# A transformer layer over small graphs on eight cores: the order of the first loads, and three moves in the instruction queues of VectorE and ScalarE

## The chip, the cores and the metric

One Trainium2 chip, all 8 cores, each with the same program on its own 16 of the 128 graphs (64 nodes each) and its own copy of the weights; the cores exchange nothing. The metric is the device time of one execution in microseconds, that of the slowest core. The kernel before takes 296.14 us (median of 3 runs, 295.82 to 296.17).

## The reference

```python
def _layernorm(x, g, b, eps=1e-05):
    mu = jnp.mean(x, axis=-1, keepdims=True)
    var = jnp.var(x, axis=-1, keepdims=True)
    return (x - mu) * jax.lax.rsqrt(var + eps) * g + b
B, S, H = x.shape                       # 128, 64, 512; 8 heads of 64
nx = _layernorm(x, ln1_g, ln1_b)
q = (nx @ Wq + bq).reshape(B, S, HEADS, HEAD_DIM)
k = (nx @ Wk + bk).reshape(B, S, HEADS, HEAD_DIM)
v = (nx @ Wv + bv).reshape(B, S, HEADS, HEAD_DIM)
scores = jnp.einsum('bqhd,bkhd->bhqk', q, k) / np.sqrt(HEAD_DIM)
scores = jnp.where(adj_mask[:, None, :, :], scores, NEG)
attn = jax.nn.softmax(scores, axis=-1)
out = jnp.einsum('bhqk,bkhd->bqhd', attn, v).reshape(B, S, H)
x = x + (out @ Wo + bo)
nx = _layernorm(x, ln2_g, ln2_b)
return x + jax.nn.gelu(nx @ W1 + b1, approximate=False) @ W2 + b2   # W1 512 x 2048
```

## The kernel before

A core has 1024 tokens, in 8 row tiles of 128 tokens (`rows`, x0 to x7), two groups of four. Products keep near fp32 accuracy by cutting each operand into a high part (rounded to fp32r) and a low part (the rest), and three products, hi by lo, hi by hi, lo by hi. The high parts are copies on ScalarE (`cut_hi`, L592; `hi_zT`, `hi_h`, L679), the low parts subtractions on Pool or VectorE (`cut_lo`, `lo_zT`, `cut_h`, L957).

The program is one hand-written list of instructions for each engine. Each runs its list in order, and semaphores join them. What stands later in a list can't pass what waits.

SyncE (SP) issues all loads but one: x0, x1, the four 128-row chunks of Wv, x2, x3 (L395 to L400), then Wq, Wk and the rest. Each of the first is 256 KB.

The start, for row tile m: `row_stats(m)` (VectorE, waits for xm), `mean_and_variance(m)` (VectorE), `norm_power(m)` (Pool, rstd = var to the power -1/2), `normalise(m)` (VectorE, writes z), `turn(m)` (TensorE, four 128x128 transposes into PSUM), `full_zT(m)` (ScalarE; for tile 0 `full_zT0` on VectorE, L896; gain and bias), `hi_zT(m)` (ScalarE), `lo_zT(m)` (VectorE), and then `first_v(m)` (TensorE, L1204), the 12 products with Wv. `turn(m + 1)` stands within `first_v(m)`. TensorE's list begins with filler products (`warm_up`, L1400) ahead of and behind turn(0). VectorE's list is L1020 to L1040: statistics of tile 0, statistics of tile 1 (L1022), normalise(0), variance of tile 1, full_zT0, normalise(1), lo_zT(0), statistics of tile 2, the cut of the fourth chunk of Wv (L1029), variance of tile 2, and so on. Pool's is rstd(0), rstd(1), the cuts of Wv0 to Wv2, rstd(2), rstd(3) (L516 to L522). ScalarE's is cut_hi of Wv0, hi_zT(0), cut_hi of Wv1 to Wv3, full_zT(1) and on (L715).

After it come the Q and K units of the first group (dense products), attention of its four tiles woven with the V, Q and K units of the second, attention of the second four tiles woven with the first half of the MLP's hidden products, and then the rest of the MLP (`down(r)` multiplies hidden block r with W2; `cut_h(r)` on VectorE makes the parts of block r, for r = 0 and 1 with a cast of its own for the high part, L963, and from r = 2 on with `hi_h(r)` on ScalarE). In the second four tiles' attention (L1088 to L1099) VectorE does for each: mask and shift of the next tile, the low part of the output, normalise of the tile before, divide of the next tile (the softmax's sum, reciprocal and product), residual, statistics.

Of the kernel before, what the change touches and what calls it, by code (L numbers as in the profile page):

```python
# [29 lines left out]
KC = DIM // P  # L30
FC = FF // P
HP = HEADS // 2
GS = P // NODES
SL = 4
# [42 lines left out]
def build_program():  # L77
# [27 lines left out]
    with ctx:  # L105
# [190 lines left out]
        late_h_hi_ready = sem("late_h_hi_ready")  # L296
# [73 lines left out]
        @block.sync  # L370
        def _(sp):
            def load_x(n):
                sp.dma_start(rows[:, n, :], x_v[n, :, :]).then_inc(x_loaded[n], 16)

            def load_wv(c):
                sp.dma_start(wv[2][:, c, :], chunked(Wv)[:, c, :]).then_inc(wv_loaded[c], 16)

            def load_w1(g):
                sp.dma_start(w1[g][2][:, :, :], w1_v[g, :, :, :]).then_inc(w1_loaded[g], 16)

            def load_left(j):

                g = j % (PAIRS // 2)
                halves = ((0, 0), (1, 0), (1, 1)) if j < PAIRS // 2 else ((0, 0), (0, 1), (1, 0), (1, 1))
                for k, (f_half, k_half) in enumerate(halves):
                    sp.dma_start(left_raw[j][k][:, :, :], w1_quarter[f_half, k_half, g, :, :, :])\
                      .then_inc(left_loaded[j], 16)

            def load_w2(c):
                sp.dma_start(w2[c][2][:, :], w2_v[c, :, :]).then_inc(w2_loaded[c], 16)  # L390

            def load_square(parts, w, sems, c):
                sp.dma_start(parts[2][:, c, :], chunked(w)[:, c, :]).then_inc(sems[c], 16)

            load_x(0)  # L395
            load_x(1)
            for c in range(KC):
                load_wv(c)
            for n in range(2, SL):
                load_x(n)  # L400
            for c in range(KC):
                load_square(wq, Wq, wq_loaded, c)
            for c in range(KC):
                load_square(wk, Wk, wk_loaded, c)
            sp.dma_start(cols_sb[:, :], cols).then_inc(cols_loaded, 16)
            for n in range(SL, SUBS):
                load_x(n)
            sp.dma_start(bv_row[:, :], row(bv)).then_inc(bv_loaded, 16)
            sp.dma_start(adj_b[:, :, :], adj).then_inc(adj_loaded, 16)
            sp.dma_start(wo[2][:, :, :], chunked(Wo)).then_inc(wo_loaded, 16)  # L410
            sp.dma_start(bo_row[:, :], row(bo)).then_inc(bo_loaded, 16)
            sp.dma_start(b2_row[:, :], row(b2)).then_inc(b2_loaded, 16)
            load_w2(0)
            load_w2(1)

            sp.wait_ge(unit_done, UNITS + ORDER[1].index(K0 - 1) + 1)
            load_w1(0)
            sp.wait_ge(unit_done, UNITS + QK_DONE[1])
            load_w1(1)

            sp.wait_ge(unit_done, HIDDEN0 + KC)
            load_left(0)
            sp.wait_ge(s_done, SUBS)
            for c in range(2, 6):
                load_w2(c)
            sp.wait_ge(pv_done, SUBS)
            for c in range(6, 8):
                load_w2(c)
            sp.wait_ge(unit_done, HIDDEN0 + PAIRS)
            load_left(1)  # L430
            sp.wait_ge(masked, SUBS)
            sp.wait_ge(o_done, SUBS)
            for c in range(8, 10):
                load_w2(c)
            load_left(2)
            for c in range(10, FC):
                load_w2(c)

            sp.wait_ge(p4_done, 2)
            load_left(3)  # L440
            sp.wait_ge(p4_done, 4)
            load_left(4)
            sp.wait_ge(p4_done, 6)
            load_left(5)
            load_left(6)
            sp.wait_ge(p4_done, 8)
            load_left(7)
            for n in range(SUBS):
                sp.wait_ge(out_ready, n + 1)
                sp.dma_start(out_v[n, :, :], rows[:, n, :]).then_inc(out_stored, 16)  # L450
            sp.wait_ge(out_stored, 16 * SUBS)
# [139 lines left out]
        def _(act):  # L591
# [73 lines left out]
            def gelu(r):  # L665

                if r < PAIRS:
                    act.wait_ge(stash_out, r + 1)
                    ins = act.activation(h_rows(r), h_rows(r), ACT.Gelu)
                else:  # L670
                    if r < FC:
                        act.wait_ge(c21_ready, r - PAIRS + 1)
                    else:
                        act.wait_ge((c22_ready, c12_ready)[r % 2], (r - FC) // 2 + 1)
                    c = w2_chunk(r)
                    ins = act.activation(h_rows(r), h_rows(r), ACT.Gelu, bias=b1_col[:, c:c + 1])  # L676
                ins.then_inc(h_ready, 1)

            def hi_h(r):  # L679

                i, k = (r - 2) // FC, (r - 2) % FC
                if k == FC - 1:
                    act.wait_ge(acc_done, SL * (i + 1))
                else:
                    act.wait_ge(mlp_done, (FC - 1) * i + k + 1)
                act.wait_ge(h_ready, r + 1)
                act.activation(h_hi[:, r % 2, :], h_rows(r), ACT.Copy).then_inc(late_h_hi_ready, 1)  # L687

# [127 lines left out]
                    cut_hi(W2_CHUNK + 3)  # L816

            gelu(1)
            full_zT(SUBS + SL + 2)
            gelu(2)  # L820
            cut_hi(W2_CHUNK + 6)
# [50 lines left out]
        def _(dve):  # L872
# [84 lines left out]
            def cut_h(q):  # L957

                dve.wait_ge(h_ready, q + 1)
                if q == 0:  # L960
                    dve.wait_ge(pv_done, SL)
                if q < 2:
                    dve.tensor_copy(h_hi[:, q % 2, :], h_rows(q)).then_inc(h_hi_ready, 1)  # L963
                    dve.wait_ge(h_hi_ready, q + 1)
                else:
                    dve.wait_ge(late_h_hi_ready, q - 1)
                dve.tensor_tensor(h_lo[:, q % 2, :], h_rows(q), h_hi[:, q % 2, :].bitcast(FP32), ALU.subtract)\  # L967
                   .then_inc(h_parts_ready, 1)

# [49 lines left out]

            row_stats(0)  # L1020
            mean_and_variance(0)
            row_stats(1)  # L1022
            normalise(0)
            mean_and_variance(1)
            full_zT0()
            normalise(1)
            lo_zT(0)
            row_stats(2)
            cut_lo(V_CHUNK + KC - 1)  # L1029
            mean_and_variance(2)  # L1030
            row_stats(3)
            normalise(2)
            mean_and_variance(3)
            lo_zT(1)
            normalise(3)
# [52 lines left out]
            for n in range(SL, SUBS - 1):  # L1088
                apply_mask(n + 1)
                shift(n + 1)  # L1090
                lo_o(n)
                if n > SL:
                    normalise(SUBS + n - 1)
                divide(n + 1)
                residual(n)
                row_stats(SUBS + n)
                mean_and_variance(SUBS + n)
# [420 lines left out]
```

## Time and profile before

| | |
|---|---|
| median of 3 runs | 296.14 us |
| the profiled execution | 295.9 us |
| its span, slowest of 8 cores (core 1) | 294.4 us |
| spans of the eight cores | 292.6 to 294.4 us |
| PE busy | 286.2 us (97%) |
| DVE / ACT / POOL busy | 168.1 / 146.8 / 156.7 us |
| mean granted TensorE clock | 1.000 on six cores, 0.999 on core 3, 0.994 on core 7 |

Times in the rows are microseconds from the start of the span, PE is TensorE, PEld its weight loads, DVE VectorE, ACT ScalarE, POOL GpSimd, SPq the queue of SyncE. L12 is line 12 of the kernel. A row of a timeline gives start, duration, engine, line, operation, output<-inputs, shapes and count, and in brackets for how long the engine stood idle before it and what it waited for. Neighbours of one line are merged into one row, x2 or x4, with the time from the first's start to the last's end. A landing is counted from the start of the issue. A row by microseconds gives the stretch, its length, the busy share and count of PE, PEld, DVE, ACT and POOL, then the granted clock (1.00 is full speed), the DMA engines' share and GB/s. The row of a load alone gives its duration in ns (min/median/max) and the start of the first and the last.

### The profile page before, as it was taken

The numbers are of one execution on the slowest core, as the hardware profiler recorded it, in microseconds if no ns is written. First come the engines' busy times: TensorE is split into PE (matmuls) and PEld (weight loads), VectorE is DVE, ScalarE is ACT, GpSimd is POOL, SyncE is SP. The second block draws the span as 40 slices with busy tenths as digits, with TensorE's granted clock in tenths as the row PEclk, the third lists the DMA queues.
The fourth block names the chain that finished last, engine by engine and source line by source line (L and its number), as shares of the span: only waits on it lengthen the run. The fifth ranks groups of instructions, "written<-read, shape, count | busy, mean of one in ns | idle before, by whom it ended". The sixth has DMA issues, their size and how long they took to land.

```text
span 294.4 us, 5345 instructions; the slowest of 8 cores (292.6 to 294.4 us)
## 1 busy us (share of the span) xinstructions
PE 286.2 (97%) x1745; PEld 231.8 (79%) x1745; DVE 168.1 (57%) x265; ACT 146.8 (50%) x280; POOL 156.7 (53%) x128
## 2 busy tenths in 40 slices
PE   7989999999999999998999999999999999999995
PEld 6867888777877877777777888888888888888884
DVE  3747621676584647767599844574855644332234
ACT  2676379341476456657869527514235443333230
POOL 2634963891035005977840695998979995000000
PEclk9999999999999999999999999999999999999999
DMA  5998100004004000170398003040555300000003
GB/s 143 321 294 258 42 0 3 0 2 145 0 3 144 2 0 2 22 196 37 103 238 231 1 0 92 19 120 24 120 169 143 145 0 0 2 0 1 0 0 145
DMA packets 16299, 23.31 MB, mean 79 GB/s; under 512 B 1416, under 2 KB 8720, under 8 KB 16272
## 3 DMA queue, kind: packets, MB, share of 16 engines
q1 hardware_dynamic: 16256, 22.96, 27.0%
q8 instruction: 15, 0.25, 0.3%
q14 instruction: 12, 0.10, 0.1%
q10 hardware_dynamic: 16, 0.00, 0.0%
HBM read 20.86 MB, written 2.10 MB: 78 GB/s over the span
## 4 chain that ended last, share of the span: by engine, by line
PE 79%; ACT 6%; DMA 4%; issue 4%; DVE 3%; POOL 2%; SPq 1%; DVEq 0%; ACTq 0%; POOLq 0%
PE ps_unit L1163 12%; PE ps_unit L1165 11%; PE ps_unit L1164 11%; PE ps_o L1163 5%; PE ps_o L1165 5%; PE ps_o L1164 5%; PE ps_pair L1163 4%; PE ps_pair L1165 4%; PE ps_pair L1164 4%; ACT zT_full L609 3%; DMA rows<-x 3%; PE ps_pT L1163 2%; PE ps_pT L1165 2%; PE ps_pT L1164 2%; DMA left_raw<-W 2%
## 5 line engine op out<-in xcount | busy, mean ns | idle before, releaser
L471 POOL TENSOR_TENSOR w_lo<-w_raw,w_hi 128x512 fp32r<-128x512 f32 x24 | 33.2, 1406 | 17.4 <-ACT w_hi L596 17.4
L490 POOL TENSOR_TENSOR left_raw<-left_raw,left_raw 128x512 f32<-128x512 f32 x24 | 35.2, 1473 | 13.3 <-DVE T_lo L988 9.6
L967 DVE TENSOR_TENSOR h_lo<-h,h_hi 128x512 fp32r<-128x512 f32 x24 | 23.7, 986 | 21.7 <-ACT h_hi L687 21.4
L513 POOL TENSOR_TENSOR left_part<-left_raw,left_part 128x512 fp32r<-128x512 f32 x20 | 27.8, 1416 | 7.6 <-ACT left_part L698 7.6
L687 ACT ACTIVATE h_hi<-h 128x512 fp32r<-128x512 f32 x22 | 13.9, 633 | 29.2 <-PE ps_o L1165 28.1
L465 POOL TENSOR_TENSOR rstd<-var_eps,neg_half 128x1 f32<-128x1 f32 x16 | 9.7, 610 | 35.2 <-DVE var_eps L886 35.2
L1163 PE MATMUL ps_o<-w_lo,h_hi 128*128 128x512 f32 x64 | 24.9, 389 | 0.0
L1165 PE MATMUL ps_o<-w_hi,h_lo 128*128 128x512 f32 x64 | 24.9, 389 | 0.0
L1164 PE MATMUL ps_o<-w_hi,h_hi 128*128 128x512 f32 x64 | 24.9, 389 | 0.0
L676 ACT ACTIVATE h<-h,cols_sb 128x512 f32<-128x512 f32 x16 | 11.5, 716 | 23.6 <-DVE h L1003 23.6
L698 ACT ACTIVATE left_part<-left_raw 128x512 fp32r<-128x512 f32 x20 | 11.6, 621 | 16.1 <-POOL left_raw L490 16.1
L967 DVE TENSOR_TENSOR h_lo<-snap,h_hi 128x512 fp32r<-128x512 f32 x8 | 5.9, 741 | 17.0 <-ACT h_hi L687 17.0
L908 DVE TENSOR_TENSOR zT_lo<-zT_full,zT_hi 128x512 fp32r<-128x512 f32 x8 | 5.5, 690 | 15.9 <-ACT zT_hi L618 15.9
L879 DVE BATCH_NORM_STATS2 stats<-rows 128x6 f32<-128x512 f32 x16 | 11.1, 692 | 5.7 <-DMA rows<-x 4.8
L1165 PEld LDWEIGHTS ps_o<-w_hi,h_lo 128*128 128x128 f32 x64 | 12.0, 188 | 2.5
L1164 PEld LDWEIGHTS ps_o<-w_hi,h_hi 128*128 128x128 f32 x64 | 12.0, 188 | 2.5
L1163 PEld LDWEIGHTS ps_o<-w_lo,h_hi 128*128 128x128 f32 x64 | 12.0, 188 | 2.5
L596 ACT ACTIVATE w_hi<-w_raw 128x512 fp32r<-128x512 f32 x24 | 13.8, 623 | 0.0
L609 ACT ACTIVATE yT_full<-ps_zT,cols_sb 128x128 f32<-128x128 f32 x32 | 12.0, 460 | 3.2 <-PE ps_zT L1235 3.2
L1163 PE MATMUL ps_unit<-zT_lo,wk_hi 128*128 128x512 f32 x32 | 13.2, 413 | 0.0
L1163 PE MATMUL ps_pair<-w_lo,h_hi 128*128 128x512 f32 x32 | 12.8, 399 | 0.4 <-DVE h_lo L967 0.4
L1163 PE MATMUL ps_unit<-zT_lo,wq_hi 128*128 128x512 f32 x32 | 12.8, 399 | 0.2 <-ACT v L626 0.2
(186 smaller groups left out, 821.0 us busy)
## 6 DMA issues: line engine op xcount, KB each, us to landing
left_raw<-W SPq DMA_DIRECT2D x28, 256.0 KB, 4.8
w_raw<-W SPq DMA_DIRECT2D x16, 256.0 KB, 6.6
rows<-x SPq DMA_DIRECT2D x8, 256.0 KB, 7.7
w_raw<-W SPq DMA_DIRECT2D x2, 1024.0 KB, 6.1
out<-rows SPq DMA_DIRECT2D x8, 256.0 KB, 2.1
wv_raw<-Wv SPq DMA_DIRECT2D x4, 256.0 KB, 6.3
wq_raw<-Wq SPq DMA_DIRECT2D x4, 256.0 KB, 7.9
wk_raw<-Wk SPq DMA_DIRECT2D x4, 256.0 KB, 8.0
```

The source lines that it names most:

```text
L471: pool.tensor_tensor(lo, raw, hi.bitcast(FP32), ALU.subtract).then_inc(w_ready_pool, 1)
L490: pool.tensor_tensor(out[:, :, :], a[:, :, :], b[:, :, :], sign).then_inc(left_sums, 1)
L513: pool.tensor_tensor(lo[:, :, :], raw[:, :, :], hi[:, :, :].bitcast(FP32), ALU.subtract)\
L596: act.activation(hi, raw, ACT.Copy).then_inc(w_hi_ready, 1)
L609: act.activation(full[:, c, :], turned(m)[:, c, :], ACT.Identity, bias=beta_col[:, c:c + 1], scale=g_col[:, c:c + 1]).then_inc(zT_full_rea ...
L676: ins = act.activation(h_rows(r), h_rows(r), ACT.Gelu, bias=b1_col[:, c:c + 1])
L687: act.activation(h_hi[:, r % 2, :], h_rows(r), ACT.Copy).then_inc(late_h_hi_ready, 1)
L698: act.activation(hi[:, :, :], raw[:, :, :], ACT.Copy).then_inc(left_hi_ready, 1)
L967: dve.tensor_tensor(h_lo[:, q % 2, :], h_rows(q), h_hi[:, q % 2, :].bitcast(FP32), ALU.subtract)\
L1163: pe.matmul(ps, lhs_hi, rhs_lo, start=start, stop=False, skip_group_check=adds_on)
L1164: pe.matmul(ps, lhs_hi, rhs_hi, start=False, stop=False, skip_group_check=adds_on)
L1165: return pe.matmul(ps, lhs_lo, rhs_hi, start=False, stop=stop, skip_group_check=adds_on)
```

## The change

The loads of SyncE come in the order x0, Wv0, Wv1, x1, Wv2, x2, Wv3, x3. In VectorE's list of the start, normalise(0) stands ahead of row_stats(1), mean_and_variance(2) ahead of the cut of the fourth chunk of Wv, and normalise(2) ahead of row_stats(3). In the second four tiles' attention divide(n + 1) stands ahead of normalise(SUBS + n - 1). The high part of hidden block 1 is made by ScalarE (hi_h(1), behind gelu(1)) and no longer by VectorE.

```diff
--- before.py
+++ after.py
@@ -393,11 +393,13 @@
                 sp.dma_start(parts[2][:, c, :], chunked(w)[:, c, :]).then_inc(sems[c], 16)
 
             load_x(0)
+            for c in range(2):
+                load_wv(c)
             load_x(1)
-            for c in range(KC):
-                load_wv(c)
-            for n in range(2, SL):
-                load_x(n)
+            load_wv(2)
+            load_x(2)
+            load_wv(3)
+            load_x(3)
             for c in range(KC):
                 load_square(wq, Wq, wq_loaded, c)
             for c in range(KC):
@@ -678,11 +680,12 @@
 
             def hi_h(r):
 
-                i, k = (r - 2) // FC, (r - 2) % FC
-                if k == FC - 1:
-                    act.wait_ge(acc_done, SL * (i + 1))
-                else:
-                    act.wait_ge(mlp_done, (FC - 1) * i + k + 1)
+                if r >= 2:
+                    i, k = (r - 2) // FC, (r - 2) % FC
+                    if k == FC - 1:
+                        act.wait_ge(acc_done, SL * (i + 1))
+                    else:
+                        act.wait_ge(mlp_done, (FC - 1) * i + k + 1)
                 act.wait_ge(h_ready, r + 1)
                 act.activation(h_hi[:, r % 2, :], h_rows(r), ACT.Copy).then_inc(late_h_hi_ready, 1)
 
@@ -816,6 +819,7 @@
                     cut_hi(W2_CHUNK + 3)
 
             gelu(1)
+            hi_h(1)
             full_zT(SUBS + SL + 2)
             gelu(2)
             cut_hi(W2_CHUNK + 6)
@@ -959,11 +963,11 @@
                 dve.wait_ge(h_ready, q + 1)
                 if q == 0:
                     dve.wait_ge(pv_done, SL)
-                if q < 2:
+                if q < 1:
                     dve.tensor_copy(h_hi[:, q % 2, :], h_rows(q)).then_inc(h_hi_ready, 1)
                     dve.wait_ge(h_hi_ready, q + 1)
                 else:
-                    dve.wait_ge(late_h_hi_ready, q - 1)
+                    dve.wait_ge(late_h_hi_ready, q)
                 dve.tensor_tensor(h_lo[:, q % 2, :], h_rows(q), h_hi[:, q % 2, :].bitcast(FP32), ALU.subtract)\
                    .then_inc(h_parts_ready, 1)
 
@@ -1019,17 +1023,17 @@
 
             row_stats(0)
             mean_and_variance(0)
+            normalise(0)
             row_stats(1)
-            normalise(0)
             mean_and_variance(1)
             full_zT0()
             normalise(1)
             lo_zT(0)
             row_stats(2)
+            mean_and_variance(2)
             cut_lo(V_CHUNK + KC - 1)
-            mean_and_variance(2)
+            normalise(2)
             row_stats(3)
-            normalise(2)
             mean_and_variance(3)
             lo_zT(1)
             normalise(3)
@@ -1089,9 +1093,9 @@
                 apply_mask(n + 1)
                 shift(n + 1)
                 lo_o(n)
+                divide(n + 1)
                 if n > SL:
                     normalise(SUBS + n - 1)
-                divide(n + 1)
                 residual(n)
                 row_stats(SUBS + n)
                 mean_and_variance(SUBS + n)
```

## Rows read from the trace of the kernel before

**Rows 1.** The page, part 4: the chain that ended last, by engine.

```profile
PE 79%; ACT 6%; DMA 4%; issue 4%; DVE 3%; POOL 2%; SPq 1%; DVEq 0%; ACTq 0%; POOLq 0%
```

**Rows 2.** Span and mean granted TensorE clock of two cores.

```profile
core 1: 294.4 us, clock 1.000
...
core 7: 294.0 us, clock 0.994
```

**Rows 3.** Timeline of ACT: the first Q output, core 1, then core 7.

```profile
28.55 0.69 ACT L629 ACTIVATE qT<-ps_unit,cols_sb 128x512 f32<-128x512 f32 x1 [1.09 <-PE ps_unit L1165]
...
29.26 0.69 ACT L629 ACTIVATE qT<-ps_unit,cols_sb 128x512 f32<-128x512 f32 x1 [1.09 <-PE ps_unit L1165]
```

**Rows 4.** Timeline of core 1 in the start, all engines.

```profile
4.05 0.69 DVE L879 BATCH_NORM_STATS2 stats<-rows 128x6 f32<-128x512 f32 x1 [4.05 <-DMA rows<-x]
...
5.24 0.69 DVE L879 BATCH_NORM_STATS2 stats<-rows 128x6 f32<-128x512 f32 x1
...
8.06 1.37 DVE L902 TENSOR_SCALAR zT_full<-ps_zT,ln_cols 128x128 f32<-128x128 f32 x4 [1.06 <-PE ps_zT L1235]
...
9.52 0.63 ACT L618 ACTIVATE zT_hi<-zT_full 128x512 fp32r<-128x512 f32 x1 [0.69 <-DVE zT_full L902]
...
16.03 0.63 PE L1235 MATMUL ps_zT<-ident,z 128*128 128x128 f32 x4 [0.88 <-DVE z L893]
```

**Rows 5.** Timeline of core 7 in the start.

```profile
9.90 0.63 ACT L596 ACTIVATE wv_hi<-wv_raw 128x512 fp32r<-128x512 f32 x1 [4.58 <-DMA wv_raw<-Wv]
10.43 0.61 ACT L618 ACTIVATE zT_hi<-zT_full 128x512 fp32r<-128x512 f32 x1
...
11.30 0.47 PE L1222 MATMUL ps_unit<-wv_hi,zT_hi 128*128 128x512 f32 x1 [2.25 <-ACT zT_hi L618]
...
16.74 0.63 PE L1235 MATMUL ps_zT<-ident,z 128*128 128x128 f32 x4
```

**Rows 6.** Timeline of core 0 in the start.

```profile
9.22 0.63 ACT L618 ACTIVATE zT_hi<-zT_full 128x512 fp32r<-128x512 f32 x1 [2.39 <-DVE zT_full L902]
...
10.11 0.47 PE L1222 MATMUL ps_unit<-wv_hi,zT_hi 128*128 128x512 f32 x1 [0.97 <-ACT zT_hi L618]
...
10.51 2.98 POOL L471 TENSOR_TENSOR wv_lo<-wv_raw,wv_hi 128x512 fp32r<-128x512 f32 x2 [1.44 <-ACT wv_hi L596]
...
13.46 0.54 POOL L465 TENSOR_TENSOR rstd<-var_eps,neg_half 128x1 f32<-128x1 f32 x1
...
14.91 0.63 PE L1235 MATMUL ps_zT<-ident,z 128*128 128x128 f32 x4
```

**Rows 7.** The load of Wv1 alone, issue and landing: core 1, core 7.

```profile
L376 SPq DMA_DIRECT2D wv_raw<-Wv x1: 432/432/432, 3.0 to 3.0; - x1
...
DMA to landing us min/median/max: 6.2/6.2/6.2
...
L376 SPq DMA_DIRECT2D wv_raw<-Wv x1: 429/429/429, 2.9 to 2.9; - x1
...
DMA to landing us min/median/max: 7.6/7.6/7.6
```

**Rows 8.** Core 7 from 13 to 14 us: busy engines, clock, DMA.

```profile
13.00:14.00 1.00, 1.00 (x4) 0.81 (x4) 1.00 (x2) 1.00 (x3) 1.00 (x2) 0.50 1.02 361
```

**Rows 9.** Timeline of core 1, last attention tile and first MLP products.

```profile
133.92 0.55 DVE L893 TENSOR_SCALAR z<-rows,moments,rstd 128x512 f32<-128x512 f32 x1 [1.49 <-POOL rstd L465]
...
135.47 1.83 DVE L940 TENSOR_TENSOR probs<-probs,rowrec 128x512 f32<-128x512 f32 x1
...
137.55 0.63 PE L1259 MATMUL ps_pT<-ident,probs 128*128 128x128 f32 x4 [0.83 <-DVE probs L940]
...
149.83 0.43 DVE L963 CAST h_hi<-h 128x512 fp32r<-128x512 f32 x1
...
151.31 0.47 PE L1163 MATMUL ps_pair<-w_lo,h_hi 128*128 128x512 f32 x1 [0.35 <-DVE h_lo L967]
```

**Rows 10.** Timeline of core 6, the same division.

```profile
134.45 0.69 DVE L940 TENSOR_TENSOR probs<-probs,rowrec 128x512 f32<-128x512 f32 x1
```

## The prediction, made before the changed kernel was run

> **What bounds the kernel now.** I read the chain of waits first: TensorE (PE) carries 79% of the span, all other work together the rest [rows 1]. So an edit counts only where PE stands still for it. Next the spans by core, since the time is that of the slowest: 294.4 us on core 1, 294.0 on core 7, the others 292.6 to 293.9 [rows 2]. Then I asked where PE is still bound by others. That is the start, up to the first Q unit, whose output ACT takes at 28.55 on core 1 and at 29.26 on core 7 [rows 3]. From there to the end core 1 needs 294.4 - 28.55 = 265.85 us and core 7 needs 264.7. The other cores fall into the same two groups, so a microsecond lost in the start is one of the span. Two things have to be worked out: the start, and the 1.1 us between the groups.
>
> The start, in the timeline of core 1: the statistics of x0 begin at 4.05, those of x1 stand directly behind at 5.24 (x1 is there already), tile 0 is scaled (zT_full) from 8.06, ACT rounds it (zT_hi) from 9.52, and the transposes of tile 2 (turn(2)) begin at 16.03, with PE idle for 0.88 before them [rows 4]. From turn(2) on it is a fixed chain: 28.55 - 16.03 = 12.52 on core 1, 29.26 - 16.74 = 12.52 on core 7 [rows 3 to 5]. So turn(2) sets the end of the start. On core 0 it comes 14.91 - 9.22 = 5.69 after zT_hi(0): Pool cuts Wv1 and Wv2 in 2.98 from 10.51, then does rstd(2) from 13.46, then come z(2) and the turn [rows 6]. On core 1 it comes 6.51 after, as x2 lands late and VectorE (DVE) holds a weight cut ahead of the variance of tile 2. On core 7 it comes 6.31 after: Wv0 was waited for by ACT for 4.58, until 9.90, so zT_hi(0) is late (10.43) and Pool's cuts too [rows 5].
>
> **The change, part by part.** (1) The load order. On SP each issue keeps its length of some 0.43, so nothing behind is issued later. x1 moves from place 2 to place 4, Wv0 and Wv1 move up one or two places (Wv0 from 3 to 2, Wv1 from 4 to 3), Wv2 stays fifth, x2 moves from 7 to 6, Wv3 from 6 to 7, x3 stays eighth. All are 256 KB in rows of 2 KB, so I price a place by what lands in it now. Place 4 is Wv1: issued at 3.0 and landed 6.2 later on core 1, at 9.2; issued at 2.9 and landed 7.6 later on core 7, at 10.5 [rows 7]. The other six cores have 8.2 to 8.9 by the same view. In place 2 x1 was there before 5.24.
>
> What is queued behind x1? DVE runs in order: row_stats(1), mean_and_variance(1) and only then full_zT0. From the start of one tile's statistics to the next instruction after its variance are 5.24 - 4.05 = 1.19, and 0.1 from landing to start. So full_zT0 begins no earlier than x1 + 1.3: core 1 at 10.5 (now 8.06), core 7 at 11.8. ACT's zT_hi(0) follows 9.52 - 8.06 = 1.46 later: 11.95 on core 1 (now 9.52), 13.25 on core 7 (now 10.43) [rows 4, 5]. Behind it wait ACT's cuts of Wv1 to Wv3, Pool's lo parts, and PE. This is the large term.
>
> Putting row_stats(1) behind normalise(0) saves nothing for z(0): it lies today in the 0.55 of Pool's rstd(0), with DVE idle 0.16 after it (the timeline of all eight cores). Its gain is only that a late x1 no longer holds z(0).
>
> What is early now: Wv0. Core 7 loses its wait of 4.58, worth 10.43 less about 9.1, when its zT_full is ready, if x1 were there. x2 one place earlier and its variance ahead of DVE's weight cut take turn(2) back to Pool's limit, the 5.69 of core 0, on cores 1, 5 and 7. row_stats(3) behind normalise(2) delays z(3) and zT_lo(1) by about 0.8. Both are hidden: zT_lo(1) is wanted only after six more products behind turn(2), about 1.8 us, z(3) one tile later; without that cover it costs its 0.8. So turn(2) comes at 11.95 + 5.69 = 17.65 on core 1 (+1.6) and at 13.25 + 5.69 = 18.95 on core 7 (+2.2).
>
> (2) The clock. PE's warm-up products end at about 9.1 as before, but first_v(0) starts 2.4 later or more, so PE stands idle for 2.7 to 5 us instead of 0.97 on core 0 [rows 6]. Core 7 has this today after 2.25 of idleness [rows 5]: its granted clock is 0.50 in the stretch from 13 to 14, that is the 1.2 GHz level [rows 8]. Its price there: from the first product to turn(2) 16.74 - 11.30 = 5.44, against 14.91 - 10.11 = 4.80 on core 0, so 0.6. The bounds are 0 (Pool was late there too and may explain all of it) and 1.75 (half of the 3.5 us for which the clock stayed low). I take 0.6, as the one row that shows it.
> The Trainium skill, "TensorE: Matmul & The Clock Gate", Part 1, says that the default state is throttled and activity releases the throttle, so that the present filler products are cover only for a short wait; the trace agrees on core 7.
>
> (3) divide before normalise. In the last round DVE waits 1.49 for Pool's rstd before the z at 133.92, and the division of the softmax is behind it, though its exponentials are ready; its last step then meets Pool's cuts and takes 1.83 instead of 0.69 on core 6. PE waits 0.83 for it at 137.55 [rows 9, 10]. With divide first it ends before 135.5 even at 1.83, so the wait goes. z(13) is then ready by about 136, two microseconds before its turn. Next is nothing that I find.
>
> (4) hi_h(1) on ACT. DVE loses a cast of 0.43 at 149.83, which now comes ahead of h_lo(1), for which PE waits 0.35 [rows 9]. ACT gains 0.63 behind gelu(1), in a gap of 0.76 in which it waits for the turn of tile 14; full_zT(14) may be 0.1 later, and right-hand sums behind it have slack. Without this gap it would cost up to 0.6 on ACT. Together (3) and (4) are 0.83 + 0.35 = 1.18; the measured distance between the two groups of cores is 1.1, and cores 6 and 7 lack the first wait. I take 1.1 for core 1 and 0 for core 7, which already has it.
>
> **The sum.** Core 1: 294.4 + 1.6 + 0.6 - 1.1 = 295.5. Core 7: 294.0 + 2.2 + 0.6 = 296.8. The other six lie at or below core 1 by the same working. Whether a core is as unlucky with its loads as core 7 is here changes from run to run, so I take the middle, 296.1, which is 1.7 over the slowest now. The profiled execution took 295.9 (span 294.4), hence 297.6; it lies 0.24 below the median of 296.14, so 297.8.
>
> **The rivals.** *Forecast*, x1 in place 4 is late and holds full_zT0: for it speak eight landings of place 4, none before 8.2, and three orders on DVE that can't be passed. 297.8, own range 296.6 to 298.9; chance 0.60.
> *The hole belongs to Wv.* Every core moves little data between about 4.5 and 6 us, behind the first two loads. If it comes with the first touch of Wv and not with the place, it begins one transfer earlier, and x1 lands about 1.0 earlier. Against it: on core 6 the third load lands before the hole. Then core 1 is at 294.4 + 0.6 + 0.6 - 1.1 = 294.5 and core 7 at 295.8, the slowest 294.5 to 295.8, time 296.1 to 297.4; mostly no change. Chance 0.18.
> *Faster.* x1 lands by 6.3 or so, full_zT0 starts as now, and all gains stay: core 1 at 9.52 + 5.69 = 15.2 (-0.8) and -1.1, 292.5; core 4, whose start gains nothing, 293.8 - 1.1 = 292.7 is the slowest: time 294.4. It decides where x1 lands before 7.6 with the clock held. Against it: the present landings. Chance 0.12.
> A page would have it so: "DMA: Bandwidth & Descriptors" of the Trainium skill, Specifications, gives about 358 GB/s for a core's share of HBM, 0.73 us for 256 KB; three more transfers behind x0 at 4.1 would land x1 at 6.3. The trace doesn't agree: Wv1 lands at 9.2 on core 1.
> *The later moves do nothing*, since the wait at 137.55 is replaced by one for z(13) or the weights: 297.8 + 1.1 = 298.9 to 299.0. Chance 0.10.
>
> **How the numbers follow.** Faster and slower are meant beyond 0.2% (0.6 us), about what a measurement of this kernel can tell. The forecast gives 0.55 slower and 0.05 same (x1 early and clock held), the second case 0.06 slower and 0.12 same, the third 0.12 faster, the fourth 0.10 slower: 0.12 faster, 0.17 same, 0.71 slower. The range leaves out the faster case and the end of the fourth: 295.6 to 298.9.
>
> **What would show it.** In the new profile: row_stats(1) waiting on the DMA of rows for 1 to 4 us; zT_full(0) at 9.5 or later; PE idle for over 2.5 us before first_v(0) and a granted clock of 0.5 behind it; turn(2) 5.7 to 6.4 after zT_hi(0) on every core; no wait of PE for probs near 138 nor for h_lo near 151, and 264.7 from the first Q output to the end on all cores. Wrong it would be if x1 landed before 7.5.

## The result and the profile after

The kernel after takes 297.18 us (median of 7 runs), the kernel before, run beside it, 295.70 us (7 runs). The ratio is 1.0048, 95% interval 1.0034 to 1.0063: slower by 1.48 us, or 0.48%. The forecast was 297.8, that is 1.66 above the median from which it was worked out. In two of the seven runs of the kernel after four cores ran at a mean granted clock of 0.82 to 0.91 and the time was 333.3 and 336.1; the ratio leaves them out, and the median of the other five is 297.11. The profiled execution took 297.2 us with a span of 295.6.

The spans by core, the chain of waits by engine, and the place where the new wait of block 1 would be read (a row of the costliest groups), all of the kernel after:

```profile
core 0: 295.6 us, clock 0.992
core 1: 295.1 us, clock 0.994
core 5: 294.3 us, clock 0.999
```

```profile
span 295.6 us, 5346 instructions; the slowest of 8 cores (294.2 to 295.6 us)
PE 88%; ACT 5%; DMA 2%; issue 2%; DVE 1%; SPq 0%; ACTq 0%; DVEq 0%
L690 ACT ACTIVATE h_hi<-h 128x512 fp32r<-128x512 f32 x23 | 14.5, 632 | 29.4 <-PE ps_o L1169 28.4
```

All eight cores now lie within 294.2 to 295.6, against 292.6 to 294.4 before. PE's share of the chain rose from 79% to 88% although the kernel got slower [rows 1]: it counts along which engine the chain could be followed, not how well the time is used. The hidden block's high parts are 23 on ACT, one more than before, and the wait ahead of them stays PE's.

The start of core 0, the slowest, in its timeline (start, duration, engine, line, operation, and in brackets the idle time ahead and what ended it):

```profile
3.83 0.69 DVE L883 BATCH_NORM_STATS2 stats<-rows 128x6 f32<-128x512 f32 x1 [3.83 <-DMA rows<-x]
5.88 0.55 DVE L897 TENSOR_SCALAR z<-rows,moments,rstd 128x512 f32<-128x512 f32 x1 [0.81 <-POOL rstd L467]
9.10 0.69 DVE L883 BATCH_NORM_STATS2 stats<-rows 128x6 f32<-128x512 f32 x1 [2.67 <-DMA rows<-x]
10.36 1.37 DVE L906 TENSOR_SCALAR zT_full<-ps_zT,ln_cols 128x128 f32<-128x128 f32 x4
11.82 0.63 ACT L620 ACTIVATE zT_hi<-zT_full 128x512 fp32r<-128x512 f32 x1 [5.97 <-DVE zT_full L906]
12.71 0.47 PE L1226 MATMUL ps_unit<-wv_hi,zT_hi 128*128 128x512 f32 x1 [3.44 <-ACT zT_hi L620]
...
18.34 0.60 PE L1239 MATMUL ps_zT<-ident,z 128*128 128x128 f32 x4
30.84 0.69 ACT L631 ACTIVATE qT<-ps_unit,cols_sb 128x512 f32<-128x512 f32 x1 [1.09 <-PE ps_unit L1169]
```

This is the step that costs the time. DVE has z(0) at 5.88, then waits 2.67 for x1, and zT_full(0) is ready to start only at 10.36, where core 1 of before had 8.06 [rows 4]. ACT rounds it at 11.82, PE stood idle for 3.44 ahead of the first V product, the transposes of tile 2 begin at 18.34, and the first Q output is taken at 30.84. From turn(2) to that output the chain is 12.50, as before (12.52 by [rows 3 to 5]). Five of its cores, by the same rows of each (tail is the span less the first Q output, us):

| core | x1's statistics | zT_hi(0) | turn(2) | turn(2) - zT_hi(0) | clock | tail |
|---|---|---|---|---|---|---|
| 0 | 9.10 | 11.82 | 18.34 | 6.52 | 0.992 | 264.8 |
| 1 | 8.91 | 11.64 | 17.66 | 6.02 | 0.994 | 264.9 |
| 3 | 7.78 | 10.51 | 16.80 | 6.29 | 0.994 | 264.9 |
| 5 | 8.44 | 11.16 | 16.94 | 5.78 | 0.999 | 264.8 |
| 7 | 8.44 | 11.16 | 17.63 | 6.47 | 0.994 | 264.8 |

Cores 2 and 4 lie between (6.26, 6.16), core 6 is as core 5. The tail is 264.8 to 264.9 on all eight; before it was 265.7 to 265.9 on six of them and 264.7 on the other two.

The place where the tail gained, and the new wait, in core 0's timeline of the kernel after:

```profile
135.79 0.69 DVE L944 TENSOR_TENSOR probs<-probs,rowrec 128x512 f32<-128x512 f32 x1
136.40 0.54 DVE L897 TENSOR_SCALAR z<-rows,moments,rstd 128x512 f32<-128x512 f32 x1
151.10 0.69 DVE L971 TENSOR_TENSOR h_lo<-h,h_hi 128x512 fp32r<-128x512 f32 x1
153.67 1.77 DVE L971 TENSOR_TENSOR h_lo<-h,h_hi 128x512 fp32r<-128x512 f32 x1
155.69 0.47 PE L1167 MATMUL ps_pair<-w_lo,h_hi 128*128 128x512 f32 x1 [0.22 <-DVE h_lo L971]
```

The division's last step now comes ahead of z, at 0.69 in place of 1.83, and no row of PE waits for probs there. The wait of 0.35 for the low part of block 1 [rows 9] is gone too, but in its place PE waits 0.22 for that of block 2, whose subtraction took 1.77 where the one of block 1 took 0.69. That subtraction was as long in the kernel before (core 1):

```profile
152.40 1.78 DVE L967 TENSOR_TENSOR h_lo<-h,h_hi 128x512 fp32r<-128x512 f32 x1
```

There it ended at 154.18, and PE began block 2 only at 154.51, since it had already lost 0.35 at block 1.

### The profile page after: what moved, and what is told of

Its sections match the earlier page's. It is cut to its first block, busy times and chain, and to the rows that moved or that the text cites. A ratio compares the mean times of both kernels' runs of the same rounds, so it can differ in the third digit from the quotient of the medians.

```text
span 295.6 us, 5346 instructions; the slowest of 8 cores (294.2 to 295.6 us)
## 1 busy us (share of the span) xinstructions
PE 286.0 (97%) x1745; PEld 232.0 (78%) x1745; DVE 167.9 (57%) x264; ACT 147.0 (50%) x281; POOL 156.2 (53%) x128
## 4 chain that ended last, share of the span: by engine, by line
PE 88%; ACT 5%; DMA 2%; issue 2%; DVE 1%; SPq 0%; ACTq 0%; DVEq 0%
PE ps_unit L1167 14%; PE ps_unit L1168 13%; PE ps_unit L1169 13%; PE ps_o L1169 5%; PE ps_o L1168 5%; PE ps_o L1167 5%; PE ps_pair L1167 5%; PE ps_pair L1169 4%; PE ps_pair L1168 4%; ACT zT_full L611 3%; PE ps_unit L1226 3%; PE ps_pT L1168 2%; PE ps_pT L1169 2%; PE ps_pT L1167 2%; DMA rows<-x 2%
## 5 line engine op out<-in xcount | busy, mean ns | idle before, releaser
L492 POOL TENSOR_TENSOR left_raw<-left_raw,left_raw 128x512 f32<-128x512 f32 x24 | 34.6, 1447 | 12.8 <-DVE T_lo L992 9.6
L690 ACT ACTIVATE h_hi<-h 128x512 fp32r<-128x512 f32 x23 | 14.5, 632 | 29.4 <-PE ps_o L1169 28.4
```

Source lines behind the costliest of these rows:

```text
L492: pool.tensor_tensor(out[:, :, :], a[:, :, :], b[:, :, :], sign).then_inc(left_sums, 1)
```

## Experiments

The theory: x1, now fourth, holds full_zT0 on VectorE, the clock adds some 0.6, the divide gives 0.8 and hi_h(1) 0.3 back. The main rival: the new order of statistics, variances or casts costs the time and the loads do not. Each run was compared with the kernel before, run beside it on its chip.

**The two halves.** The moves without the loads (the kernel after, with the load order and the statistics of before), and the loads without the moves:

```diff
 e1, against after.py
             load_x(0)
-            for c in range(2):
-                load_wv(c)
             load_x(1)
-            load_wv(2)
-            load_x(2)
-            load_wv(3)
-            load_x(3)
+            for c in range(KC):
+                load_wv(c)
+            for n in range(2, SL):
+                load_x(n)
...
-            normalise(0)
             row_stats(1)
+            normalise(0)
```

> The changed kernel with the old load order and the statistics of x1 ahead of the first z again: only the three moves in the queues are left (variance and z of tiles 2 and 3 earlier, divide ahead of normalise, the high part of hidden block 1 on ScalarE). Theory (a late x1 costs in the start, the later moves gain 1.1): zT_hi(0) from 9.0 to 10.4 as before the change, turn(2) 5.7 to 5.9 behind it, 264.7 us from the first Q output to the end on every core; 294.6 us beside 295.7 before, 1.0 to 1.8 faster. Rival (the later moves do nothing and the waits they remove come back elsewhere): 265.8 from the first Q output on six cores, 295.4 to 295.7 us.

```diff
 e2, against before.py
             load_x(0)
-            load_x(1)
-            for c in range(KC):
+            for c in range(2):
                 load_wv(c)
-            for n in range(2, SL):
-                load_x(n)
+            load_x(1)
+            load_wv(2)
+            load_x(2)
+            load_wv(3)
+            load_x(3)
...
-            row_stats(1)
             normalise(0)
+            row_stats(1)
```

> The kernel before with the new load order and the first z ahead of the statistics of x1, nothing else. Theory: the start is that of the changed kernel (zT_full(0) from 9.0 to 10.4, first product of V at 11.4 to 12.7) and 265.8 us follow the first Q output on most cores: 298.3 us, 2.6 over before and 1.1 over the changed kernel. Rival (the later moves do nothing): 297.2 us, as the changed kernel.

Measured: the moves alone 295.11 against 295.77, ratio 0.9978 (0.9964 to 0.9993). The loads alone 297.79 against 295.77, 1.0068 (1.0047 to 1.0088). The parts add up: -0.22% and +0.68% make +0.46%, and the whole was +0.48%. The moves gave 0.66 us, less than the 1.0 to 1.8 expected, and the loads cost 2.0 where 2.6 was expected. The loads alone are 0.6 over the kernel after (1.0068 against 1.0048), between the 1.1 of the theory and the 0 of its rival, and the two intervals overlap. Rows of the moves alone, the span of its slowest core, 5, its statistics of x0 and its first Q output:

```profile
core 5: 293.6 us, clock 1.000
...
4.99 0.69 DVE L881 BATCH_NORM_STATS2 stats<-rows 128x6 f32<-128x512 f32 x1 [4.99 <-DMA rows<-x]
...
28.74 0.69 ACT L629 ACTIVATE qT<-ps_unit,cols_sb 128x512 f32<-128x512 f32 x1 [1.09 <-PE ps_unit L1167]
```

The tail is 264.8 to 265.0 on all cores, the clock 1.000, turn(2) 5.69 to 5.79 behind zT_hi(0). But the slowest core is one whose x0 landed late (statistics at 4.99, 3.8 to 4.4 on the others, hence zT_hi(0) at 10.45). The late moves do nothing for such a delay; the other seven cores lie at 292.2 to 292.8. With the loads alone the wait for probs is there on six cores, here on one of them:

```profile
138.88 0.63 PE L1261 MATMUL ps_pT<-ident,probs 128*128 128x128 f32 x4 [0.83 <-DVE probs L942]
```

**The loads out of the kernel after.** Only the load order goes back, by the first hunk of e1's diff; the statistics of x1 stay behind z(0).

> The changed kernel with the old load order alone put back; the first z stays ahead of the statistics of x1. Theory: x1 lands by 5.3, the statistics of x1 start at 6.4 instead of 5.2, their variance ends about when turn(0) does, zT_full(0) is 0 to 0.15 later than before: 295.1 to 295.3 us, as the kernel with the three moves alone; so the load order is the whole loss. Rival (the place of the statistics costs by itself, since full_zT0 now ends behind them): 295.7 or more.

Measured 295.17 against 295.63, 0.9983 (0.9968 to 0.9997). So the load order is the whole loss, some 0.65% or 1.9 us (1.0048 over 0.9983), and the other moves together gain. Its slowest core (1) has the old trouble instead, Wv0 late in place 3:

```profile
10.34 0.63 ACT L596 ACTIVATE wv_hi<-wv_raw 128x512 fp32r<-128x512 f32 x1 [5.03 <-DMA wv_raw<-Wv]
```

**The clock.** Nine more filler products behind turn(0), so that PE is idle for less time while x1 is awaited.

```diff
-WARM_UP = (9, 7)
+WARM_UP = (9, 16)
```

> The changed kernel with 16 filler products behind turn(0) in place of 7, which reach to about 11 us; the loads and VectorE's list are those of the changed kernel. Theory (x1 holds zT_full(0), and the lower clock adds some 0.6): zT_hi(0) unchanged at 10.5 to 11.8, granted clock 1.00 from 14 to 18, turn(2) 5.8 behind zT_hi(0) on all eight cores in place of 6.0 to 6.5; 296.6 us, 0.4 to 0.7 under the changed kernel's 297.2 and still 0.9 over before. Rival (the clock is the main part of the loss): at or under the 295.7 of before. Rival (Pool's cuts and not the clock set turn(2)): 297.2, no change.

Measured 296.61 against 295.77, 1.0028 (1.0014 to 1.0042), some 0.6 us below the kernel after; the two intervals overlap, so the size is rough. In the profiled execution the granted clock was 1.00 from 12 to 17 us on all eight cores, and turn(2) came 5.78 to 6.03 behind zT_hi(0). By microseconds (stretch, length, busy share and count of PE, PEld, DVE, ACT, POOL, granted clock, DMA share, GB/s), first core 0 and core 5 of the kernel after, then core 0 of this run:

```profile
15.00:16.00 1.00, 1.00 (x4) 0.81 (x3) 0.04 (x1) 0.91 (x3) 1.00 (x1) 0.50 1.02 289
...
15.00:16.00 1.00, 0.69 (x4) 0.32 (x3) 0.00 (x0) 0.48 (x1) 1.00 (x2) 1.00 0.52 197
```

```profile
15.00:16.00 1.00, 0.68 (x3) 0.29 (x3) 0.00 (x0) 0.56 (x1) 1.00 (x2) 1.00 0.99 371
```

At 0.50, the 1.2 GHz level, PE is busy all the time; at 1.00 a third of it is spare. That fits a price of only 0.3 to 0.8 us in the kernel after: at full clock z(2), behind Pool's cuts, sets turn(2), and the lower clock, which lasts from about 14 to 18 us on core 0, makes PE only a little later than that. (The run with x1 third, below, has a core that pays more.) Core 5 kept its clock without more fillers. Its fillers behind turn(0) took 2.63 and those of core 6 3.09, where the other six cores have 1.73 to 1.81; what made them longer was not tried. So core 5 was idle for only 0.76, core 6 for 1.27, the others for 2.18 to 3.44:

```profile
8.66 2.63 PE L1404 MATMUL ps_unit<-ident 128*128 128x128 f32 x14
12.05 0.47 PE L1226 MATMUL ps_unit<-wv_hi,zT_hi 128*128 128x512 f32 x1 [0.76 <-ACT zT_hi L620]
```

**Take away what waits for x1.** If it is the order on VectorE that makes a late x1 costly, full_zT0 ahead of row_stats(1) should give the time back. Pool's cut of Wv0 had to go ahead of rstd(1) for the same reason.

```diff
             norm_power(0)
-            norm_power(1)
             cut_lo(V_CHUNK)
+            norm_power(1)
...
             normalise(0)
+            full_zT0()
             row_stats(1)
             mean_and_variance(1)
-            full_zT0()
```

> The changed kernel with the new load order kept, but full_zT0 ahead of the statistics of x1 on VectorE, and Pool's cut of Wv0 ahead of rstd(1): nothing of tile 0 stands behind x1 any more. Theory (the loss is the wait behind x1 in the queues, not the loads themselves): zT_full(0) from 7.3 to 8.6 and zT_hi(0) from 8.8 to 10.1 though x1 lands at 8 to 9 as in the changed kernel; next late is z(1), so turn(1) at about 11.3 within the first V products; turn(2) at 14.8 to 15.5; 294.6 us, 2.6 under the changed kernel. Rival (the new order of loads slows the weights themselves, or z(1) takes the place of full_zT0 with its whole delay): 296 to 297.2 us.

Measured 298.95 against 295.77, 1.0105 (1.0083 to 1.0127): slower than the kernel after, and the expectation (294.6) missed by over 4 us. Rows of core 2 of this run (z(0), Pool's cut, the statistics of x1, PE's turn(1)), then of core 0:

```profile
5.91 1.63 DVE L897 TENSOR_SCALAR z<-rows,moments,rstd 128x512 f32<-128x512 f32 x1 [0.80 <-POOL rstd L467]
6.00 1.26 POOL L473 TENSOR_TENSOR wv_lo<-wv_raw,wv_hi 128x512 fp32r<-128x512 f32 x1 [0.20 <-ACT wv_hi L598]
9.79 0.68 DVE L883 BATCH_NORM_STATS2 stats<-rows 128x6 f32<-128x512 f32 x1
13.37 1.09 PE L1239 MATMUL ps_pT<-ident,z 128*128 128x128 f32 x4 [2.05 <-DVE z L897]
...
7.43 1.37 DVE L906 TENSOR_SCALAR zT_full<-ps_zT,ln_cols 128x128 f32<-128x128 f32 x4 [1.04 <-PE ps_zT L1239]
```

Core 0 shows that the order does what it should: zT_full(0) at 7.43 and zT_hi(0) at 8.89, 2.9 earlier. Two things took it away. On seven cores Pool's cut runs beside z(0), which then takes 1.40 to 1.63 instead of 0.55, and all behind it is 0.8 to 1.1 later. And tile 1 now stands behind tile 0: on core 2 x1 has landed at 7.8, but its statistics wait for full_zT0 and begin at 9.79 (8.53 in the kernel after). So z(1) is late too, and PE, which reaches turn(1) within first_v(0), waits 2.05 for it. The page "SBUF — State Buffer" of the Trainium skill, Who interferes with whom, says that a VectorE operation in its two-port mode and a GpSimd operation lock each other out of a shared pair of ports for a whole instruction; the trace fits it (the 1.63 is about one cut of 1.26 and a remainder of z), though no row names the mode of z.

**The same, without that collision.** Pool waits for z(0) ahead of the cut, lo_zT(0) goes ahead of normalise(1), and PE has four products of tile 0 ahead of turn(1), not one.

```diff
             norm_power(0)
-            norm_power(1)
+            pool.wait_ge(z_ready, 1)
             cut_lo(V_CHUNK)
+            norm_power(1)
...
             normalise(0)
+            full_zT0()
             row_stats(1)
             mean_and_variance(1)
-            full_zT0()
-            normalise(1)
             lo_zT(0)
+            normalise(1)
...
-            first_v(0, 1)
+            first_v(0, 4)
```

> The changed kernel with its load order and nothing of tile 0 behind x1: full_zT0 ahead of the statistics of x1, the low part of zT(0) ahead of z(1), Pool's cut of Wv0 ahead of rstd(1) but only from z(0) on (so it can't run beside z(0), as it did in the run where this was tried before, where z(0) took 1.63 instead of 0.55), and turn(1) behind the first four V products. Theory (the loss is what stands behind x1 in the queues): zT_hi(0) from 8.9 to 10.2, no drop of the clock, turn(2) at 15.0 to 15.7, so 295.1 to 295.6, as the three moves alone, with x1 landing at 8 to 9 all the same. Rival (a late x1 can't be hidden, its z and turn hold the first V products): 296.5 or more.

Measured 297.38 against 295.94, 1.0047 (1.0034 to 1.0060), no better than the kernel after: the rival was right. Core 2 of this run:

```profile
7.43 1.37 DVE L907 TENSOR_SCALAR zT_full<-ps_zT,ln_cols 128x128 f32<-128x128 f32 x4 [0.96 <-PE ps_zT L1240]
11.30 1.41 DVE L898 TENSOR_SCALAR z<-rows,moments,rstd 128x512 f32<-128x512 f32 x1 [0.52 <-POOL rstd L467]
11.44 0.63 ACT L599 ACTIVATE wv_hi<-wv_raw 128x512 fp32r<-128x512 f32 x1 [0.88 <-DMA wv_raw<-Wv]
12.86 1.03 PE L1240 MATMUL ps_pT<-ident,z 128*128 128x128 f32 x4 [0.17 <-DVE z L898]
17.24 0.60 PE L1240 MATMUL ps_zT<-ident,z 128*128 128x128 f32 x4
```

Tile 0 is through early, and yet turn(2) comes at 17.24. The statistics of x1 again begin behind full_zT0 (8.90), z(1) meets Pool's cuts (1.41), and ACT waits for the fourth chunk of Wv, seventh among the loads, which holds PE's fourth product and turn(1) behind it. A late x1 is passed on through tile 1 even when tile 0 does not stand behind it. Whether some other order hides it stays open.

**The statistics back ahead of z(0), with the new loads.** This prices the one move of the change that belongs to the load order.

```diff
-            normalise(0)
             row_stats(1)
+            normalise(0)
```

> The changed kernel with the statistics of x1 ahead of the first z again, the new load order kept. Theory: now z(0) waits for x1 as well; from its start to zT_full(0) are 1.5 us, so zT_full(0) comes at x1 + 2.3 in place of x1 + 1.3, that is at 10.1 to 11.4: 298.1 us, 0.9 over the changed kernel. It prices the move of the statistics, which was the change's own answer to the late x1. Rival (TensorE's filler products behind turn(0) now reach to the first V product and hold the clock, which pays for it): 297.2 to 297.5, no change.

Measured 297.97 against 295.63, 1.0079 (1.0065 to 1.0093), 0.9 above the kernel after, as expected. Core 4: z(0), that stood ready, goes behind the wait for x1, and zT_full(0) starts 2.56 behind the statistics and not 1.26.

```profile
8.65 0.69 DVE L883 BATCH_NORM_STATS2 stats<-rows 128x6 f32<-128x512 f32 x1 [3.56 <-DMA rows<-x]
9.27 0.53 DVE L897 TENSOR_SCALAR z<-rows,moments,rstd 128x512 f32<-128x512 f32 x1
11.21 1.37 DVE L906 TENSOR_SCALAR zT_full<-ps_zT,ln_cols 128x128 f32<-128x128 f32 x4 [1.06 <-PE ps_zT L1239]
```

**x1 early, all else as in the kernel after.** Once through ScalarE's queue, once third on SP.

```diff
 e7
                 load_wv(c)
-            load_x(1)
             load_wv(2)
...
             act.dma_start(ln1_rows[:, :], ln1).then_inc(ln1_loaded, 16)
+            act.dma_start(rows[:, 1, :], x_v[1, :, :]).then_inc(x_loaded[1], 16)
 e10
             load_x(0)
-            for c in range(2):
-                load_wv(c)
+            load_wv(0)
             load_x(1)
+            load_wv(1)
             load_wv(2)
```

> The changed kernel, with x1 loaded from ScalarE's queue right behind the small load of ln1, and SyncE's order x0, Wv0, Wv1, Wv2, x2, Wv3, x3; all lists and waits of the other engines as in the changed kernel. Theory (the loss of the start is that x1 lands late and full_zT0 stands behind it): x1 lands by 5 to 6 as the load of place 2 did, zT_full(0) from 7.4 to 8.7, zT_hi(0) from 8.9 to 10.1, no drop of the granted clock, 264.8 us behind the first Q output: 295.0 us, as the kernel with the three moves alone (295.1) and 2.1 under the changed kernel. Rival (in the run with full_zT0 ahead of the statistics of x1 the start stayed late, so the new order of the weights, not x1, is the loss): 296.5 to 297.2.

> The changed kernel with the loads x0, Wv0, x1, Wv1, Wv2, x2, Wv3, x3: x1 in place 3, between the old place 2 and the new place 4. Theory (the time follows the landing of x1): place 3 landed at 5.4 to 10.3 in the runs so far, mostly 6 to 8.5, and zT_full(0) comes at x1 + 1.3 on each core; so most cores start as in the kernel with the three moves, and one or two late ones, up to 1.5 us later than the rest, set the time: 296.0 to 296.8, between 295.1 and 297.2. Rival (only the fourth place is behind a gap in the transfers, the third is not): 295.1.

Measured: on its own queue 295.75 against 295.63, 1.0004 (0.9991 to 1.0017), where 295.0 was expected; third 296.43 against 295.94, 1.0027 (1.0009 to 1.0046), as expected. With its own queue x1 landed at 5.5 to 7.3 on seven cores, and these have spans of 292.6 to 293.3. The order of the weights is that of the kernel after, so on these cores the loss goes with x1 and not with the weights. On core 0 it landed at 8.9, and its span is 295.5. Core 0, then core 3 of this run:

```profile
8.99 0.69 DVE L883 BATCH_NORM_STATS2 stats<-rows 128x6 f32<-128x512 f32 x1 [2.52 <-DMA rows<-x]
10.25 1.37 DVE L906 TENSOR_SCALAR zT_full<-ps_zT,ln_cols 128x128 f32<-128x128 f32 x4
...
6.71 0.69 DVE L883 BATCH_NORM_STATS2 stats<-rows 128x6 f32<-128x512 f32 x1
8.21 1.37 DVE L906 TENSOR_SCALAR zT_full<-ps_zT,ln_cols 128x128 f32<-128x128 f32 x4 [0.26 <-PE ps_zT L1239]
```

With x1 third seven cores lie at 293.1 to 294.2 and core 5, whose x1 came at 8.6 and whose clock fell, at 296.2. The last two rows are its z(2) and turn(2):

```profile
8.68 0.69 DVE L883 BATCH_NORM_STATS2 stats<-rows 128x6 f32<-128x512 f32 x1 [1.98 <-DMA rows<-x]
13.00:15.00 2.00, 2.00 (x9) 1.71 (x8) 1.79 (x4) 1.53 (x5) 2.00 (x2) 0.50 0.95 301
16.26 0.55 DVE L897 TENSOR_SCALAR z<-rows,moments,rstd 128x512 f32<-128x512 f32 x1 [0.52 <-POOL rstd L467]
18.87 0.60 PE L1239 MATMUL ps_zT<-ident,z 128*128 128x128 f32 x4
```

Here the lower clock cost more than in the kernel after. It lasted from 12 to 18 us, turn(2) came 2.1 behind the end of z(2) and 7.47 behind zT_hi(0) (11.40), against 5.78 to 5.79 on the other seven: 1.7 us for the clock, beside the lateness of x1.

So within one execution of one kernel a core's span follows the landing of its x1, and the drop of the clock that comes with the longest idle time of PE. That is the plainest evidence for the mechanism, and it shows what the metric does: one unlucky core of eight sets the time.

**The later moves, one at a time, in the kernel before.** The division ahead of normalise, and hi_h(1) on ScalarE (the three places of the change's diff that name it).

```diff
                 lo_o(n)
+                divide(n + 1)
                 if n > SL:
                     normalise(SUBS + n - 1)
-                divide(n + 1)
```

> The kernel before with divide ahead of normalise in the second four tiles' attention, nothing else. Theory: the wait of TensorE for probs near 137 goes and 264.9 us follow the first Q output on all cores, since the two cores of the kernel before that lacked this wait had 264.7; the high part of hidden block 1 is then not needed for it: 295.1 us or 0.2 more. Rival (both moves are needed, as I added them): 265.1 to 265.2 behind the first Q output.

```diff
             gelu(1)
+            hi_h(1)
             full_zT(SUBS + SL + 2)
...
-                if q < 2:
+                if q < 1:
                     dve.tensor_copy(h_hi[:, q % 2, :], h_rows(q)).then_inc(h_hi_ready, 1)
...
-                    dve.wait_ge(late_h_hi_ready, q - 1)
+                    dve.wait_ge(late_h_hi_ready, q)
```

> The kernel before with the high part of hidden block 1 on ScalarE, nothing else. In the changed kernel TensorE waits 0.22 for the low part of block 2 at 155.69, where the kernel before waited 0.35 for that of block 1. Theory (the wait has only moved one block on): 0.35 goes, some 0.2 comes back, 265.7 us follow the first Q output where it was 265.8; 295.5 to 295.7, no difference to be measured. Rival (my sum: the whole 0.35 is gained): 265.4 to 265.5.

Measured: the division alone 294.96 against 295.63, 0.9982 (0.9966 to 0.9999); hi_h(1) alone 296.36 against 295.94, 1.0022 (1.0001 to 1.0042), so no gain and perhaps a small loss (a single run at 299.45 weighs in it). With the division first the transposes of the probabilities come without a wait (no idle time in brackets) on core 1, and the tail is 264.7 to 264.9 on all eight:

```profile
136.02 0.60 PE L1259 MATMUL ps_pT<-ident,probs 128*128 128x128 f32 x4
```

With hi_h(1) alone the wait for probs stays, on the four cores with a tail of 265.8 or 265.9, and the wait for the low part of block 2 is there as in the kernel after (core 2):

```profile
136.79 0.63 PE L1261 MATMUL ps_pT<-ident,probs 128*128 128x128 f32 x4 [0.83 <-DVE probs L942]
153.74 0.47 PE L1165 MATMUL ps_pair<-w_lo,h_hi 128*128 128x512 f32 x1 [0.24 <-DVE h_lo L969]
```

**The division and the moves of tile 2.** The variance of tile 2 ahead of the weight cut, normalise(2) ahead of row_stats(3), and the division as above, in the kernel before.

```diff
             row_stats(2)
-            cut_lo(V_CHUNK + KC - 1)
             mean_and_variance(2)
-            row_stats(3)
+            cut_lo(V_CHUNK + KC - 1)
             normalise(2)
+            row_stats(3)
```

> The kernel before with two of the moves: divide ahead of normalise, and variance and z of tile 2 ahead of the cut of Wv3 and of the statistics of x3. Old loads, the high part of hidden block 1 on VectorE. Theory (the divide is the gain, the early z(2) takes turn(2) to Pool's limit on the cores where x2 lands late): turn(2) 5.7 to 5.9 behind zT_hi(0) on all cores, 264.8 us behind the first Q output, 294.9 us beside 295.7 before. Rival (z(2) early only moves a wait, since Pool's rstd(2) stands behind its cuts anyway): as the divide alone, 0.9982 of before.

Here the kernel before took 304.01 and this one 303.43, with a mean granted clock of 0.96 on cores 4 to 7 of its profiled execution, so what it is worth is left open. On cores 0 to 3 (0.991 to 0.992) turn(2) follows zT_hi(0) by 5.69 to 5.79.

The fastest versions are thus the division alone (0.9982), the three moves with the old loads (0.9978), and the kernel after with the old loads (0.9983); the intervals can't tell them apart, and all lie below the kernel before and the kernel after.

## Why the prediction was right, and where it was not

- **x1 in place 4 holds full_zT0: right.** DVE waits for it on every core, zT_full(0) begins 1.26 behind the statistics (1.2 to 1.3 in the prediction) and zT_hi(0) 1.46 behind that. The loads' loss, 1.9 to 2.0 us by e2 and e3, is a little under the sum's +1.6 and +0.6 for core 1, and well under its +2.2 and +0.6 for core 7.
- **The landing: half right.** Place 4 was priced at 8.2 to 10.5 and landed at 7.7 to 9.0 (median 8.3, where Wv1 had 8.7 in that place). The slowest core (0, 9.0) is near core 1's price (9.2), and no core of this run was as unlucky as core 7 of before. So the span came out at 295.6 where the middle of 295.5 and 296.8 was forecast. In the medians, where good and bad luck both occur, the change is +1.48 against +1.66. Part of that nearness is luck: the loads cost 1.9 to 2.0 and not 2.2 to 2.8, and the moves gave 0.66 and not 1.1 on the core that would have gained, so two errors offset each other.
- **"The hole belongs to Wv": refuted as a mechanism, not by the time,** which lies in both ranges. That rival has Wv0, now second, land behind the hole. It landed at 4.5 to 5.7 on all cores. By half microseconds, the stretch with little data lies around 4.5 to 5.5 on the cores of both kernels, about when the second load lands, be that x1 or Wv0. Still, x1 came 0.4 earlier in the median than Wv1 in that place, in the direction of this rival's 1.0. By microseconds from 4 to 7, core 1 of before and then core 0 of after:

```profile
4.00:5.00 1.00, 1.00 (x6) 0.75 (x5) 0.84 (x2) 0.00 (x0) 0.00 (x0) 1.00 0.14 14
5.00:6.00 1.00, 1.00 (x6) 1.00 (x6) 0.83 (x3) 0.18 (x1) 0.55 (x1) 1.00 0.25 84
6.00:7.00 1.00, 0.83 (x4) 0.56 (x4) 0.79 (x3) 0.00 (x0) 0.00 (x0) 1.00 0.99 342
```

```profile
4.00:5.00 1.00, 1.00 (x6) 0.75 (x5) 0.78 (x3) 0.00 (x0) 0.00 (x0) 1.00 1.67 258
5.00:6.00 1.00, 1.00 (x6) 1.00 (x6) 0.20 (x2) 0.72 (x2) 0.55 (x1) 1.00 0.29 82
6.00:7.00 1.00, 1.00 (x5) 0.78 (x5) 0.43 (x1) 0.00 (x0) 0.00 (x0) 1.00 1.33 291
```

  The last column is GB/s. The hole is there in both, shorter on core 0 of the second, and it doesn't move with the first touch of Wv. What makes it was not tried.
- **The clock, 0.6: right within its bounds.** On the slowest core PE was idle for 3.44 ahead of the first V product, the clock was 0.50 behind it, and that core paid 6.52 less the 5.7 to 5.8 at full clock, 0.7 to 0.8; the others at that clock paid 0.3 to 0.8. Taking it away gave about 0.6. The 1.7 of core 5 with x1 third lies near the upper bound of 1.75, so 0.6 is no fixed price.
- **Turn(2) at Pool's limit behind zT_hi(0), 5.69: right** wherever the clock was full (5.69 to 5.79 in e1, 5.78 on cores 5 and 6 of after), but not on every core with the old loads: in e3 cores 2, 5 and 6, whose Wv0 came late (cut from 8.6 to 9.2), have 6.3 at full clock. The delay of z(3) and zT_lo(1) is hidden: turn(2) to the first Q output is 12.50 with and 12.52 without it.
- **The divide, 0.83: right in its place and its cause, a little small.** Alone it cuts the tail by 1.0 to 1.1 on the cores that had the wait, which is all that the sum gave both later moves.
- **hi_h(1), 0.35: the term that missed.** "DVE loses a cast, which comes ahead of h_lo(1)" is true and PE's wait for block 1 is gone. But the sum took the wait as lost and didn't ask for the next one: 0.22 to 0.24 for h_lo of block 2. That subtraction takes 1.77 to 1.78 in both kernels; in the kernel before it was hidden behind the 0.35. The gain is about nothing. The sum survived as 1.1, and not 1.18, had been taken from the distance between the two groups of cores.
- **"Core 1 gains 1.1, core 7 nothing": right in kind.** In the profiled execution of before, 1.1 off the six cores would leave core 7 at 294.0, only 0.4 under the slowest. That can explain why the moves alone gave 0.66 and not 1.1; no run shows it by itself. Why some cores lack the wait for probs in the kernel before is shown only as far as [rows 10] goes: in e9 four cores had it and four had not.
- **"row_stats(1) behind normalise(0) saves nothing" held for the old loads only,** as the prediction said; with the new ones it saves 0.9 (e6).

## What to carry to other kernels

Order the first loads by what stands behind each in the queues that can't be passed, not by which operand a product reads first: here Wv0 was there some seven microseconds ahead of its first product, while x1, behind which VectorE held the scaling of tile 0 and then tile 1, came about three later than before (2.7 to 4.3). Price a place in the order by what lands there on the unluckiest core, as one of eight sets the time. And when an edit removes a wait, look for the same wait one block further on before its gain is booked.

## What the runs showed of the hardware that was not expected

- Places in one queue of 256 KB loads are uncertain by more than a transfer: the third landed between 5.4 and 10.3 us over the cores and runs, with each core on the same program, while a whole load at the 342 GB/s of a full stretch is 0.8. An issue from a second queue (e7) brought x1 early on seven cores and not on the eighth. It was the third issue in time, at 1.6 to 1.7, and its landings (median 7.2) are those of x1 third in the one queue (e10, 7.2), so the second queue itself gained nothing that can be seen, and Wv0 landed at 5.0 to 8.7 beside it where it had 4.5 to 5.7.
- A VectorE operation of 0.55 beside Pool's subtraction of 1.26 takes 1.40 to 1.63 (e5, e11).
- A TensorE at 1.2 GHz in the first V products cost 0.3 to 0.8 us in the kernel after, where another engine's limit lay close behind, and 1.7 on the core of e10 where the low clock lasted from 12 to 18 us.
- The 14 filler products behind turn(0) took 1.73 on most cores and 2.6 to 3.2 on some (cores 5 and 6 of after, core 1 of before), and PE then stood idle for less time.
